# Two pairs of score passes moved next to each other in the last attention layer

## What was changed

`beside` hangs extra steps behind the numbered places of the schedule, `firsts` gives the first passes of each place. Slots 3 and 4, then 5 and 6, become neighbours in the first block; later slots 16 and 17 and slots 18 and 19 do. The normalisation of the second half ("fz") now comes behind slot 4, the key projection ("fk") ahead of slot 5, and the maxima turn "M" of unit 2 one place earlier. `attention_steps` puts the "M" of unit 8 (slots 16 to 19) one place behind a place with two first passes and two behind one with one, so it moves a place earlier too.

```diff
@@ -1210,11 +1210,11 @@
     b = front_steps(2, 1)
     steps.insert(steps.index(("S", 1, 23)) + 1, ("F", 2, 1))
     beside = {2: [("pc", 1, 1)], 3: [("po", 1, 1), b["fs"]],
-              4: [("F", 2, 3), b["fz"], ("F", 2, 4), awake(2), b["ft"]],
-              5: [("M", 2, 1), ("F", 2, 5), b["fk"]], 6: [("F", 2, 6), b["fq"]], 7: [("M", 2, 2), ("F", 2, 7), b["fv"]],
-              8: [("M", 2, 3)], 13: [("F", 2, 16)], 14: [("F", 2, 17)], 15: [("F", 2, 18)]}
+              4: [("F", 2, 3), ("F", 2, 4), b["fz"], awake(2), b["ft"]],
+              5: [("M", 2, 1), b["fk"], ("F", 2, 5), ("F", 2, 6)], 6: [b["fq"], ("M", 2, 2)], 7: [("F", 2, 7), b["fv"]],
+              8: [("M", 2, 3)], 13: [("F", 2, 16), ("F", 2, 17)]}
     seconds = [(), (), (), (0,), (1,), ()] + alone(range(2, 26)) + paired(range(26, 32))
-    firsts = [()] * 8 + alone(swapped(range(8, 16))) + alone(range(19, 32))
+    firsts = [()] * 8 + alone(swapped(range(8, 16))) + [(18, 19)] + alone(range(20, 32))
     return steps + attended(2, seconds, firsts, beside, 8)
```

## The program it belongs to

```python
# last sublayer, 16 heads of 8, per batch of 512 tokens
h = _layernorm(x, ln1_g, ln1_b)
q, k, v = h @ Wq, h @ Wk, h @ Wv          # split into heads
scores = q @ k.T / sqrt(8)
attn = softmax(scores, axis=-1)            # needs the maximum of each row of scores
x = x + (attn @ v) @ Wo
# then: layernorm, top 2 of 8 experts, each 128 -> 512 -> 128 with gelu
```

## Baseline

| | us |
|---|---|
| median of 3 runs (511.3, 511.45, 533.07) | 511.45 |
| the profiled execution's own time | 511.24 |
| span in the profile, slowest core (core 0) | 509.3 |
| spans of the other cores | 507.2 to 508.7 |
| TensorE busy | 478.6 (94%) |
| VectorE busy | 298.2 (59%) |
| ScalarE busy | 216.1 (42%) |
| granted TensorE clock, core 0 | 0.998 of full speed |

### One profiled run, no edit

How to read it: one execution, slowest core, us unless ns; L and a number is a source line. 1 busy time by engine, 2 the same in 40 slices (tenths; PEclk the granted TensorE clock), 3 DMA queues, 4 the chain that set the end, 5 groups by cost and what they waited for, 6 DMA issues and landing times.

```text
span 509.3 us, 9603 instructions; the slowest of 8 cores (507.2 to 509.3 us)
## 1 busy us (share of the span) xinstructions
PE 478.6 (94%) x3689; PEld 324.9 (64%) x3689; DVE 298.2 (59%) x865; ACT 216.1 (42%) x454; POOL 81.8 (16%) x110
## 2 busy tenths in 40 slices
PE   5998999999899999999999998989999999998996
PEld 4634565557774545558988776555655555598996
DVE  4398666755788777732335562884668886234211
ACT  1425222313303555556444333357445455654442
POOL 5583444600320000000000002212100000000000
PEclk9999999999999999999999999999999999999999
DMA  6779100000000000000000000000000000000000
GB/s 193 192 182 249 18 0 0 2 1 3 0 1 1 2 1 1 1 2 1 1 1 1 0 2 1 1 2 1 2 1 1 1 2 2 1 1 1 10 1 11
DMA packets 14187, 11.43 MB, mean 22 GB/s; under 512 B 3096, under 2 KB 11328, under 8 KB 14144
## 3 DMA queue, kind: packets, MB, share of 16 engines
q1 hardware_dynamic: 14144, 10.83, 8.2%
HBM read 10.57 MB, written 0.26 MB: 21 GB/s over the span
## 4 chain that ended last, share of the span: by engine, by line
PE 82%; DVE 9%; ACT 4%; issue 2%; DMA 1%; POOL 1%; SPq 0%; DVEq 0%; ACTq 0%
PE ps L687 13%; PE ps L1506 12%; PE ps L1606 11%; PE ps L1596 11%; PE ps L1478 10%; PE ps L1527 8%; ACT probs_t L1733 3%; PE ps L1491 2%; PE ps L1537 2%; PE ps L747 1%; PE ps L1614 1%; DMA a_wk<-in_L_attn_a_Wk 1%; PE ps L1448 1%; DVE row_max L1941 1%; DVE m_tile_max L460 1%
## 5 line engine op out<-in xcount | busy, mean ns | idle before, releaser
L1733 ACT ACTIVATE probs_t<-ps 128x512 f32<-128x512 f32 (+1 forms) x176 | 91.2, 579 | 79.7 <-PE ps L1506 79.7
L1506 PE MATMUL ps<-queries_and_max,key_variants 32*128 32x256 f32 (+1 forms) x704 | 90.5, 388 | 6.8 <-ACT probs_t L1733 6.2
L1478 PE MATMUL ps<-key_variants,query_groups 32*128 32x512 f32 (+3 forms) x448 | 95.2, 520 | 0.1
L1506 PEld LDWEIGHTS ps<-queries_and_max,key_variants 32*128 32x128 f32 x704 | 60.5, 184 | 31.4 <-issue 29.7
L1780 ACT ACTIVATE moe_hidden<-ps,ffn_b 128x256 f32<-128x256 f32 x128 | 51.9, 469 | 46.9 <-PE ps L1596 46.8
L1941 DVE TENSOR_REDUCE row_max<-ps 128x1 f32<-128x512 f32 x96 | 61.1, 684 | 16.9 <-PE ps L1478 16.5
L1606 PEld LDWEIGHTS ps<-ffn_w,moe_hidden 128*128 128x128 f32 x512 | 61.5, 192 | 1.8 <-ACT moe_hidden L1780 0.3
L1606 PE MATMUL ps<-ffn_w,moe_hidden 128*128 128x128 f32 x512 | 62.5, 275 | 0.0
L1596 PE MATMUL ps<-moe_xt,ffn_w 128*128 128x256 f32 x256 | 61.8, 384 | 0.1
L460 DVE TENSOR_REDUCE m_tile_max<-ps 128x1 f32<-128x1024 f32 x32 | 39.0, 1220 | 26.5 <-PE ps L687 26.4
L687 PE MATMUL ps<-a_wkp,m_yt 128*128 128x512 f32 x112 | 52.5, 596 | 1.2 <-DVE m_key_exponents L464 1.2
(11 more groups left out here) (265 smaller groups left out, 566.8 us busy)
## 6 DMA issues: line engine op xcount, KB each, us to landing
x_every<-in_L_attn_a_x SPq DMA_DIRECT2D x8, 256.0 KB, 7.4
ffn_w<-in_L_ffn_W SPq DMA_DIRECT2D x1, 2048.0 KB
a_wk<-in_L_attn_a_Wk SPq DMA_DIRECT2D x1, 512.0 KB, 6.5
a_wq<-in_L_attn_a_Wq SPq DMA_DIRECT2D x1, 512.0 KB, 6.7
a_wv<-in_L_attn_a_Wv SPq DMA_DIRECT2D x1, 512.0 KB, 6.2
a_wo<-in_L_attn_a_Wo SPq DMA_DIRECT2D x1, 512.0 KB, 8.8
a_w<-in_L_attn_a_W SPq DMA_DIRECT2D x2, 256.0 KB, 7.0
rope_cos<-in_rope_cos SPq DMA_DIRECT2D x1, 256.0 KB, 3.3
```

Of the source, the lines that this page charges most:

```text
L1478: last = t.matmul(o[:, at_col:at_col + wide], qg[rows, g, i * P:(i + 1) * P], kv[rows, layer % 2, variant(g), mine], start=True, stop=True)
L1506: last = t.matmul(banks.whole((*step, k))[:, at_col:at_col + many], kv[rows, layer % 2, variant(g), kt * P:(kt + 1) * P], qm[rows, unit % ...
L1733: banks.take((*step, k), s.activation(pt[:, n % 6, k, 0:wide], banks.whole((*step, k))[:, 0:wide], ACT.Exp, scale=scale))
```

## Timing with the edit

Slower: a run takes 1.9% more time than it did.

The changed kernel takes 521.21 us (median of 8 runs, 519.88 to 522.08) against 511.32 us of the kernel before: ratio 1.0194, 95% interval 1.0181 to 1.0207, 9.9 us slower.

The account below looks back on a forecast made before the run. The prediction took TensorE to bound both stretches, VectorE close behind. First block +0.3 - 0.2 us, later pair -0.5, unit 8 +0.2 summed to -0.2 us: 511.2 us, range 509.6 to 512.4 us.

Parts of the forecast that it names:

- the wait for the normalisation: First block: normalisation behind slot 4's maxima, so the turn of the second half starts 1.3 us later.
- the sum: Whole kernel: first block +0.3 - 0.2 us, later pair -0.5, unit 8 +0.2, together -0.2 us, no change.
- the slower case: Both stretches: VectorE's queue of maxima delays maxima turns and second passes a place, 1 us each, 513.5 us.
- Slots 3 and 4 were no new pair: First block: slots 3 and 4 already ran together, only VectorE's normalisation between them; 16 records in 1.18 us.
- The first block as a wash: First block: +0.3 us after new waits eat the saved pass, -0.2 us for a maxima turn no longer behind its second pass.
- a lone pass: First block: pairing slots 5 and 6 can save one first pass, 1.14 us.
- The wait for the bank of the key projection: First block: slots 5 and 6 need the bank just filled; with the later turn, eats the saving and perhaps 0.3 us more.
- The later pairs save 0.3 us: Slots 16 to 19: 16 with 17 keeps 0.5 of 1.13 us, 18 with 19 sum 0, unit 8's turn may wait 0.2.
- VectorE close behind TensorE: Between 389 and 407 us: TensorE busy 17.83 of 18.00 us, VectorE 15.65.

## Review

### Why the prediction was wrong

The kernel was forecast to stay at 511.2 us (509.6 to 512.4) and took 521.21 us.

**The main cause.** The normalisation of the second half, moved behind the maxima of slot 4, left TensorE idle for 1.44 us just ahead of the turn (the transposition of the normalised rows, which needs it), on top of 0.63 us before the filler products (products whose results nobody uses) and 0.44 us behind the turn. On core 7 of the changed kernel TensorE was busy 1.88 us between 370 and 374 us, where core 0 of the kernel before was busy 3.40 us. Behind that the granted clock fell to 0.50 (1.2 GHz) on seven of the eight cores of the profiled execution, for 17.1 to 20.5 us, and that cost 7.1 to 8.6 us; over nine executions 58 of 72 core spans show the lower mean clock. The step is enough by itself: put alone into the kernel before, it brought 8 of 14 core spans to 515.8 to 517.5 us, where none of 24 without it took over 510.6 us (ratio of the kernels 1.0189). The step is also needed: with the normalisation back in its old place the rest of the change took 515.20 us against 514.82 us of the kernel before on the same chip (ratio 1.0012). And it is the idle time that counts, not the late turn: with three more filler products in the idle time the turn was just as late, and all 18 core spans compared kept a clock of 0.998 or more.

**The step that failed: the wait for the normalisation, priced as a wait alone.** The forecast saw this wait: the turn was to start 1.3 us later, and did start 1.2 us later (3.38 us instead of 2.18 us behind GpSimd's reciprocal root). It entered in the sum as lost time against a saved pass, and nothing more. The sum had no term for the clock, nor had the slower case, 513.5 us, although the filler products at this very place, ahead of the turn, serve no other purpose than to keep TensorE busy. The missing term measured 7.1 to 8.6 us.

**The sum without the clock.** It missed too. On core 4, which kept its clock, the first block took 0.83 us more and the stretch of slots 16 to 19 took 1.25 us more, less 0.11 us behind it: 1.97 us where -0.2 us was forecast. On top of 511.3 us that makes an estimated 513.3 us, outside the range. The slower way of the forecast, 1 us of delay in each stretch and 513.5 us, is near this in size; the forecast gave slower by over 2% a chance of 0.01 and chose the other sum.

**Slots 3 and 4 were no new pair.** Right: on TensorE nothing stood between them, and their 16 records run in 1.18 us before and after. For this line of the change there was only the cost.

**The first block as a wash.** The forecast added +0.3 us and -0.2 us; measured were +0.83 us without the clock. The normalisation's move alone costs 0.59 us of it (19.26 against 18.67 us from the reciprocal root to the first rescaling). With the normalisation in its old place the pair of slots 5 and 6 gains 0.20 us, not the 1.14 us of a lone pass. The wait for the bank of the key projection, which was to cost part of that, shows no idle time of TensorE's products in the changed kernel; what they wait for there is the input of the projection itself, 0.44 us.

**The later pairs save 0.3 us.** Wrong in sign: together they lost 1.25 us (12.97 against 11.72 us, and 12.98 with them alone in the kernel). Of slots 16 and 17 the forecast kept 0.5 us as a gain; up to the second pass ahead of the next pair 0.22 us are lost instead. Of slots 18 and 19 it expected nothing, and 0.2 us of waiting for the turn of maxima of unit 8 (slots 16 to 19); around that pair 1.03 us are lost. The turn that waited is not unit 8's but that of unit 7, the last of the block before: its maxima were ready, but it waited 0.84 us for a bank, since the pair fills the whole ring of four.

**VectorE close behind TensorE** was right, and it is behind the 1.44 us and the 0.84 us alike: a pair hands VectorE four reductions of 0.65 us at once (1.29 us for two), 2.6 us of reading, for 1.2 us of products at slots 3 and 4.

### What to carry to other kernels

When a change makes TensorE wait where the kernel has filler products, price a fall of the clock beside the wait, and look at the granted clock behind it: here 1.2 us of delay came with a fall that cost 7.1 to 8.6 us. A step that costs another engine little and feeds TensorE, like this normalisation of 0.6 us, is better put ahead of the bulk readers in that engine's order. If that can't be, filler products in the idle time can keep the clock for the price of the delay; here three more did. And a pair of products that fills a whole ring of banks leaves none for the next small step: count the banks, not only the row groups.

### What the runs showed of the hardware

The fall does not follow from the program alone: the same wait of 1.44 to 1.45 us came with it on core 7 and not on core 4, and with the normalisation's move alone on 8 of the 14 core spans compared. The lower clock did not begin in the idle time of 1.44 us but when TensorE was at work again, 0.2 us (cores 2 and 5) to 1.2 us (core 1) after the projection behind the turn had started. It lasted 17.1 us on five of the seven cores and 20.5 us on cores 3 and 7, although the profile shows TensorE busy for nearly all of that stretch; at half the rate a window with 18 records in 4 us still reads as fully busy. A shorter wait did not bring it: in the kernel with the later pairs alone TensorE waited 0.84 us for a bank, and none of the 16 core spans compared shows a clock under 0.997. What decides whether a core falls, and when its clock comes back, was not tried and stays open.
